# Order of the clips on VectorE and of bias and final add on GpSimd, in a two-stage conditional residual kernel

### What does this kernel compute?

```python
# stage 1: a weight of rank 30 made for each item
U = (cond @ W_dec + b_dec).reshape(B, 513, 30)
param = einsum('bik,kj->bij', U, V)
x1 = x + einsum('bsd,bde->bse', x, param[:, :-1]) + param[:, -1][:, None]
# stage 2: one 512x512 weight, scaled on both sides for each item
styles = cond @ (affine_w / 16).T + affine_b
d = rsqrt(sum((weight * styles[:, None]) ** 2, axis=2) + 1e-8)
y = einsum('blc,oc->blo', x1 * styles[:, None], weight) * d[:, None]
out = x1 + clip(y + bias, -256, 256)
```

### Which lines change?

On VectorE the steady step takes its operations in another order. `scale_y` of tile 0 moves ahead of `x1` of tile 3; `scale_y` of tile 3 moves ahead of the clip of tile 2. On GpSimd, after the bias of tile 0, each tile is finished before the bias of the next tile is added, where before the bias of tile t came ahead of the finish of tile t-1. The last step is written out apart; there too the first scaling comes ahead of `x1` of tile 3 and of the clip of the item before. No operation is added or taken away.

```diff
@@ vector: step
                 make_x1(turn, half, 2, seen)
+                scale_y(turn, half, 0, seen)
                 make_x1(turn, half, 3, seen)
-                if seen >= 1:
-                    clip(*prev, 3)
-                scale_y(turn, half, 0, seen)
-                if last:
-                    end_whole_tile(half, 0)
-                else:
+                clip(*prev, 3)
+                if not last:
                     clip(turn, half, 0)
-                if not last:
                     stack_h(*nxt)
-                scale_y(turn, half, 1, seen)
-                if last:
-                    end_whole_tile(half, 1)
-                else:
+                    scale_y(turn, half, 1, seen)
                     clip(turn, half, 1)
-                scale_y(turn, half, 2, seen)
-                if last:
-                    end_whole_tile(half, 2)
-                if not last:
+                    scale_y(turn, half, 2, seen)
                     split_x1(*nxt)
                     make_x1(*nxt, 0, seen + 1)
                     make_x1(*nxt, 1, seen + 1)
+                    scale_y(turn, half, 3, seen)
                     clip(turn, half, 2)
-                    scale_y(turn, half, 3, seen)
-                if last:
...
+                    return
+
+                end_whole_tile(half, 0)
+                for t in range(1, NT - 1):
+                    scale_y(turn, half, t, seen)
+                    end_whole_tile(half, t)
...
@@ gpsimd: step
                 add_bias(turn, half, 0)
                 if seen >= 2:
                     finish(turn + half - 1, 1 - half, 3)
-                for t in range(1, NT):
-                    add_bias(turn, half, t)
-                    finish(turn, half, t - 1)
+                for t in range(NT - 1):
+                    finish(turn, half, t)
+                    add_bias(turn, half, t + 1)
```

More of the change, by code:

```diff
@@ L616, in step @@
                     make_x1(*nxt, 1, seen + 1)
+                    scale_y(turn, half, 3, seen)
                     clip(turn, half, 2)
-                    scale_y(turn, half, 3, seen)
-                if last:
[L621 to L629, removed]
+                    return
[3 more added lines that the diff above has]
+                    end_whole_tile(half, t)
+                eng.wait_ge(out_ready, NT * (B - 1))
+                for n, cols in enumerate(HALVES):
+                    eng.wait_ge(last_y_done, n + 1)
+                    eng.tensor_tensor(y[:, NT - 1, cols], last_ps[n][:, cols], d_all[half][:, cols], ALU.mult)\
+                        .then_inc(last_step, 1)
+                    eng.wait_ge(last_step, TILE_STEPS * (NT - 1) + HALF_STEPS * n + 1)
+                    end_tile(half, NT - 1, cols, TILE_STEPS * (NT - 1) + HALF_STEPS * n + 1)
             run_steps(eng, step)
```

### What does the profiler show before the change?

One profiled execution on the slowest core, in us unless ns is written; L12 is line 12 of the kernel. 1 busy time (PEld: TensorE's weight loads), 2 busy tenths in 40 slices (PEclk: granted clock), 3 DMA queues, 4 the chain that ended last, 5 costly groups with the idle time before them and its releaser, 6 DMA issues.

```text
span 334.9 us, 5551 instructions
## 1 busy us (share of the span) xinstructions
PE 303.6 (91%) x1931; PEld 227.4 (68%) x1931; DVE 232.8 (69%) x356; ACT 130.8 (39%) x277; POOL 166.7 (50%) x142
## 2 busy tenths in 40 slices
PE   2688997968899999999999999999999999999991
PEld 2654443846677777777777778787878787878661
DVE  0342100679496969797979787878787878787896
ACT  4582311484154243434343434343434343434200
POOL 4000000849645656565656565656565656666640
PEclk9989999879799999999999999999999999999997
DMA  6999999400514343333433343434342524252132
GB/s 189 351 384 391 386 390 367 154 9 1 194 59 145 139 141 143 142 140 133 149 137 145 125 157 125 157 125 157 117 164 110 172 110 172 103 179 94 66 150 101
DMA packets 17919, 55.85 MB, mean 167 GB/s; under 512 B 2088, under 2 KB 10620, under 8 KB 13940
## 3 DMA queue, kind: packets, MB, share of 16 engines
q1 hardware_dynamic: 17440, 55.43, 45.7%
q10 hardware_dynamic: 468, 0.28, 0.5%
HBM read 38.89 MB, written 16.81 MB: 166 GB/s over the span
## 4 chain that ended last, share of the span: by engine, by line
issue 45%; POOL 25%; DMA 13%; PE 6%; DVE 5%; SPq 2%; ACT 2%; POOLq 1%; DVEq 0%; ACTq 0%
POOL x L663 21%; DMA dec<-in_L_cond_W_dec_dram 13%; POOL y L656 3%; SPq L203 2%; DVE y L579 1%; DVE y L472 1%; PE y_ps L880 1%; PE y_ps L804 1%; PE y_ps L716 1%; ACT h_stack L313 1%; POOL x L688 1%; PE y_ps L805 1%; PE y_ps L806 1%; DVE y L581 1%; DVE y L478 1%
## 5 line engine op out<-in xcount | busy, mean ns | idle before, releaser
L656 POOL TENSOR_TENSOR y<-y,bias_all 128x512 f32<-128x512 f32 x60 | 77.2, 1288 | 94.8 <-DVE y L472 94.8
L804 PE MATMUL y_ps<-w_hi,xm_hi 128*128 128x512 f32 x236 | 98.5, 417 | 6.6 <-DVE xm_lo L448 3.3
L478 DVE TENSOR_SCALAR y<-y 128x512 f32<-128x512 f32 x60 | 71.9, 1200 | 39.2 <-POOL y L656 39.2
L806 PE MATMUL y_ps<-w_hi,xm_lo 128*128 128x512 f32 x236 | 93.8, 398 | 0.0
L805 PE MATMUL y_ps<-w_lo,xm_hi 128*128 128x512 f32 x236 | 93.7, 397 | 0.0
L663 POOL TENSOR_TENSOR x<-x,y 128x512 f32<-128x512 f32 x60 | 77.9, 1301 | 0.4 <-DVE y L478 0.4
L303 ACT ACTIVATE xt<-xt_ps 128x512 f32<-128x512 f32 x64 | 33.5, 602 | 80.4 <-PE xt_ps L752 80.4
L804 PEld LDWEIGHTS y_ps<-w_hi,xm_hi 128*128 128x128 f32 x236 | 45.0, 190 | 25.7 <-issue 8.9
L806 PEld LDWEIGHTS y_ps<-w_hi,xm_lo 128*128 128x128 f32 x236 | 44.8, 190 | 10.8
L805 PEld LDWEIGHTS y_ps<-w_lo,xm_hi 128*128 128x128 f32 x236 | 45.1, 191 | 7.9
L323 ACT ACTIVATE xm_hi<-xt_ps,tab 128x512 fp32r<-128x512 f32 x60 | 36.6, 689 | 31.3 <-PE xt_ps L780 31.2
(11 more groups left out here) (128 smaller groups left out, 270.6 us busy)
## 6 DMA issues: line engine op xcount, KB each, us to landing
x_in<-in_x_dram SPq DMA_DIRECT2D x15, 1024.0 KB, 6.6
out_dram<-x SPq DMA_DIRECT2D x15, 1024.0 KB, 4.5
dec<-in_L_cond_W_dec_dram SPq DMA_DIRECT2D x14, 1020.0 KB, 14.2
d_all<-d_dram SPq DMA_DIRECT2D x16, 256.0 KB, 3.0
dec<-in_L_cond_W_dec_dram SPq DMA_DIRECT2D x2, 540.0 KB, 11.7
x_in<-in_L_cond_weight_dram SPq DMA_DIRECT2D x1, 1024.0 KB, 8.2
x<-in_x_dram SPq DMA_DIRECT2D x1, 1024.0 KB, 11.6
out_dram<-x SPq DMA_DIRECT2D x3, 256.0 KB, 2.5
```

The source lines that it names most:

```text
L478: eng.tensor_scalar(y[:, t, :], y[:, t, :], CLAMP, -CLAMP, ALU.min, ALU.max).then_inc(clipped, 1)
L656: eng.tensor_tensor(y[:, t, :], y[:, t, :], bias_all[:, :], ALU.add).then_inc(biased, 1)
L804: eng.matmul(bank, xm_hi[half][:, c, toks], w_hi[:, c, :], start=c == 0, stop=False)
L806: last = eng.matmul(bank, xm_lo[half][:, c, toks], w_hi[:, c, :], start=False, stop=c == CT - 1)
```

### How fast was the old version?

| what | value |
|---|---|
| time, median of 3 | 334.52 us (334.31 to 335.79) |
| profiled execution, its own time / its span | 337.05 us / 334.9 us |
| TensorE matmul busy | 303.6 us (91%) |
| VectorE busy | 232.8 us (69%) |
| ScalarE busy | 130.8 us (39%) |
| GpSimd busy | 166.7 us (50%) |
| from 213 to 230 us (17 us): TensorE, VectorE, GpSimd busy | 16.52, 13.89, 10.29 us |
| granted TensorE clock in that stretch | 1.00 |
| usual distance between the starts of main matmuls | 0.23 us |
| starts around an item's third rank part (main, rank, main) | 215.18, 215.73, 216.07 us |
| starts at an item's first tile (last of the item before, first, second) | 229.50, 230.01, 230.35 us |
| two items, by the start of TensorE's first tile | 33.70 us (213.25 to 246.95 us) |

### Did it help?

New time over old: 0.961, so faster.

The changed kernel took 322.56 us (median of 4, 320.96 to 322.78) against 335.15 us for the kernel before (median of 4, 334.31 to 336.92): ratio 0.961, 95% interval 0.956 to 0.966.

What follows compares the result with a forecast made beforehand. TensorE nearly full, its period lengthened by two short waits from VectorE running late. 334.5 minus 10.5 us (0.8 us an item, some 11 over fourteen, plus one at the ending, less a little) gives 324.0 us, range 320.5 to 329.5.

Steps and rivals of the forecast that it cites:

- TensorE's two waits an item: In steady items TensorE waits for xm_lo at an item's start and x1 ahead of the third rank part; both should close.
- Contended clips: On VectorE, clips beside GpSimd's finish take 1.50 us, alone 0.41; most should run alone, 2 us an item counted saved.
- the clip of tile 3 would keep its collision: On VectorE, this clip probably gets GpSimd's next bias beside it, so 2 us an item was counted, not 3.3.
- The size of the steady gain: TensorE's steady items: closing both waits saves 0.8 us an item, an upper bound of some 11 us over fourteen items.
- the wait ahead of an item: TensorE's wait for xm_lo at an item's start: an excess of 0.28 us between two starts, and 0.11 more behind it.
- the one ahead of the third rank part: TensorE's wait for x1: 0.55 and 0.34 us between starts, excesses of 0.32 and 0.11 us.
- for waits that stay: A little taken off the summed gain in case some waits remain, leaving 10.5 us.
- The ending: The program's end, where VectorE sets the pace: may gain one more us, as its first scaling comes earlier.
- The rival: Chained bias, clip and finish push clips late, stacking of h delays the rank addition: 0.4 us an item, 340 us; slower 0.06.

### Why was the prediction right?

**The main cause.** The time of the kernel before was set by VectorE's round: per item it was busy 13.7 us and waited 3.0 us for GpSimd's bias, together all but 0.1 us of the period of 16.85 us, and it never waited for TensorE or ScalarE. TensorE alone needs 16.01 us for an item. The change shortened the clips from 1228 to 684 ns in the mean and the wait for the bias to 1.4 us an item, which brought VectorE's round under 16.01 us; TensorE's two waits an item closed, and the period became TensorE's. Shown from both sides: one more VectorE operation of 0.6 us an item raised the period of the kernel before from 16.85 to 17.44 us (342.5 us against 334.5 us), and left that of the changed kernel at 16.01 us (323.7 us, against 322.6 us without it).

**What bounds the kernel.** The prediction said that TensorE was nearly full, and that its two waits an item came from VectorE running late. That held. It did not say that VectorE was the pace itself, with no time to spare at all; in the profile before this can be read from what VectorE waited for: 33.0 us for GpSimd's bias from 112 to 300 us, and nothing for TensorE or ScalarE.

**Contended clips.** It said that a clip beside a GpSimd add takes 1.50 us and alone 0.41 us, and counted 2 us of VectorE's time an item as saved. Measured: the mean clip fell from 1228 to 684 ns, four times 0.54 = 2.2 us. That the clip of tile 3 would keep its collision held as well: it and the next one together take 1.83 us. With GpSimd's final add cut to 64 of 512 columns in the kernel before (most of the output then lacks the second stage), and no order changed, the mean clip was 473 ns and the kernel took 319.6 us. The Trainium skill, page "SBUF — State Buffer", section "Who interferes with whom", says that the pair of SBUF ports which VectorE and GpSimd share goes to whichever instruction came first, for its whole length, and that a `tensor_scalar` in a two-port mode contends for it. The traces agree on who waits: in the kernel before a clip that began at 227.20, just after a GpSimd add at 227.12, ended 0.3 us after that add did. In which mode the clip ran no run here shows.

**The size of the steady gain.** It took 0.28 + 0.11 us for the wait ahead of an item and 0.32 + 0.11 us for the one ahead of the third rank part, 0.8 us an item. Measured: 16.85 less 16.02 is 0.83 us, in thirteen periods 10.75 us (it counted fourteen; the last item has its own ending). The excess distance between starts of matmuls was the right measure: it holds the slower restart after a wait, which the listed idle times (0.2 us each) do not. The deduction "for waits that stay" was not needed; none stayed.

**The ending.** It counted 1 us; from TensorE's start on the last item to the end the time fell from 20.55 to 18.28 us, 2.3 us. This term was under-sized. VectorE paces that stretch, and its first bias add of the last item came 4.9 us behind TensorE's start on that item instead of 7.5 us. Of these 2.6 us 0.3 us was lost: GpSimd's last final add ran beside a clip of VectorE (1.40 us instead of 0.43), where before it ran beside a bias add of VectorE (1.34 us instead of 0.69). The steady part and the ending together make 13.0 us between the two profiled runs; the medians lie 12.6 us apart, and the forecast took 10.5.

**What was not in the sum.** The profiled run of the changed kernel reached item 2 another 1.28 us earlier, ahead of the steady steps. In the kernel before TensorE waited 2.1 us for a scaling there and then ran at a granted clock of 0.50 (1.2 GHz) up to 88 us; in the changed one it waited 0.6 us at the same place and kept 1.00, having been at 0.50 until 78 us, where the kernel before had left 0.50 by 75 us. This is not shown to be the change's. With one more VectorE operation an item the changed kernel waited 2.0 us at that place and had 0.60 from 84 to 88 us, while the kernel before waited 0.8 us, kept 1.00 and started item 2 at 92.48 us instead of 95.35. Such differences ahead of item 2 may also be why the times of kernels with the same period lie one or two us apart.

**What each half of the change does.** The prediction credited GpSimd's order with most of it. GpSimd's order alone took 320.9 us, but VectorE's order alone took 322.0 us: either is enough, and the two gains do not add. VectorE needed to lose 0.84 us of its round. GpSimd's order alone brought the mean clip to 682 ns and the round, read where VectorE was catching up, to 15.4 us. VectorE's order alone brought the mean clip only to 1046 ns and the wait for the bias from 3.0 to 2.6 us an item, and the round to 15.8 us, 0.2 us below TensorE's. What the two together buy over one is slack, not time: in the steady part VectorE waited for TensorE or ScalarE 0.1 us an item with its own order alone, 1.1 us with GpSimd's alone, and 2.7 us with both.

**The rival.** The prediction feared that bias, clip and final add, now in one chain through two engines, would delay the stacking of `h` and the rank addition behind it. GpSimd does now wait for clips (48.4 us from 112 to 290 us, 3.1 us at the longest), but its two adds a tile fill only 10.2 of the 16.0 us of an item, and the stacking on VectorE waits for ScalarE, not for clips. TensorE waited for nothing in that stretch.

### What carries over to other kernels?

When one engine shows short waits for another, look at what the other one waits for over whole periods. If it never waits for the first, nor for an engine that the first feeds, its own round is the pace, and any saving in that round counts, up to the distance to the next engine's own round and not beyond; a second saving then buys only slack. The sum of busy time and all waits says nothing by itself, as it fills the period on every engine. Where an elementwise VectorE operation takes about a GpSimd operation's length in some places and a third of it in others, look in the timeline for a GpSimd operation beside the long ones; here a new order on either of the two engines was enough.

### What did the runs show of the hardware?

- The clip's extra time follows the GpSimd add beside it: 1.50 us beside an add of 1.3 us, 0.53 us beside one of 0.32 us, 0.41 to 0.43 us alone. The wait is inside the clip's busy time, so the busy share of VectorE (69% before, 64% after) overstates its work.
- The other way round the cost is small: with VectorE's order alone, GpSimd adds that began after a clip took 1.40 to 1.48 us instead of 1.30.
- A VectorE add of two SBUF tiles lengthens as the clip does: in the ending of the kernel before one took 1.34 us beside a GpSimd add and the next ones 0.69 us.
- TensorE at back-to-back matmuls and a granted clock of 1.00 starts one of 512 columns every 0.23 us; the start after a wait is followed by a distance of 0.34 us, so a wait of 0.2 us costs about 0.4 us.
